# Another order of the helper calls on four engines of an eight-core Mamba-2, ternary-FFN, RWKV-style attention and mixture-of-experts kernel

### What is the reference?

```
for i in range(2):                                  # two Mamba-2 layers
    u = layernorm(h) * ln_w + ln_b
    z, xBC, dt = split(u @ in_proj.T)               # 256, 384, 4
    xBC = silu(causal_conv4(xBC) + conv_b); dt = softplus(dt + dt_bias)
    state = exp(dt * A) * state + (dt * x) B        # per token, 4 heads
    y = state . C + D * x
    h = rmsnorm(y * silu(z)) * rms_w @ out_proj.T + h
x = layernorm(x + h)
x = layernorm(x + ternary_ffn(x))                   # 128 -> 512 -> 128, exact gelu
x = layernorm(x + rwkv_attention(x))                # 1024 channels, running sums over time
x = layernorm(x + moe(x))                           # 16 experts, 4 chosen within 2 of 4 groups
```

### What was edited?

Every helper and every wait stays word for word. Only the four lists of calls are in another order. The diff's core, with the parts that matter below:

```diff
 # gpsimd
-            gated_wout(0)
             diagonal(0)
+            diagonal(1)
             steps(0)
-            fade(0)
             steps(1)
-            diagonal(1)
             steps(2)
             steps(3)
+            gated_wout(0)
             masked(0)
             decayed(0)
-            gated_wout(1)
+            decayed(1)
             masked(1)
             fade(1)
...
             steps(4)
             steps(5)
+            steps(6)
+            decayed(4)
             masked(4)
+            gated_wout(1)
+            steps(7)
             fade(4)
-            decayed(4)
-            steps(6)
+            fade(5)
+            decayed(5)
             masked(5)
...
+            decayed(10)
             fade(9)
+            decayed(11)
             fade(10)
-            decayed(10)
             masked(10)
+            steps(12)
+            fade(11)
             masked(11)
-            add_input(1)
...
-            masked(12)
             decayed(13)
-            fade(12)
             masked(13)
-            steps(15)
+            ffn_input(0)
             fade(13)
-            decayed(14)
+            add_input(1)
             masked(14)
-            ffn_input(0)
-            fade(14)
             hidden_squares(0, 0)
             hidden_squares(0, 1)
+            decayed(14)
+            fade(14)
 # tensor
             turn_in(0)
+            project_dt(0)
             project_x(0, 0)
-            project_dt(0)
...
-            differences(10)
-            chunk_front(10)
-            turn_y(8)
-            turn_in(3)
-            chunk_back(9)
             project_x(3, 0)
+            project_dt(3)
+            project_x(3, 1)
+            project_x(3, 2)
             project_out(8)
-            project_x(3, 1)
-            project_dt(3)
-            chunk_front(11)
+            differences(11)
             turn_y(9)
-            differences(11)
-            project_x(3, 2)
+            project_z(3, 0)
+            project_z(3, 1)
             chunk_back(10)
-            project_z(3, 0)
             project_out(9)
-            project_z(3, 1)
-            chunk_back(11)
-            turn_y(10)
             differences(12)
             chunk_front(12)
+            turn_y(10)
+            chunk_back(11)
             project_out(10)
...
-            stay_warm(5, flat4(p_diff), G)
             x2_turn(0)
...
+            keys(1, 1)
+            stay_warm(5, flat4(p_diff), G)
+            x2_turn(1)
             keys(2, 0)
+            gather(0, 0)
...
             att_start()
             stay_warm(12, turns[1])
+            stay_warm(4, turns[1])
             att_out(0)
...
             att_out(7)
-            stay_warm(4, turns[1])
             route_in()
...
             experts_in(4)
+            stay_warm(2, flat4(p_diff))
             experts_in(5)
...
             comb_turn()
-            stay_warm(2, flat4(p_diff))
             comb_spread(0)
 # vector
-            ternary(0)
-            chunk_front(10)
-            low_rows()
-            chunk_back(9)
-            residual(8)
-            convolution(3, 0, 0)
-            softplus_in(3)
-            convolution(3, 0, 1)
-            convolution(3, 1, 0)
-            chunk_front(11)
-            convolution(3, 1, 1)
-            softplus_out(3)
-            convolution(3, 1, 2)
-            convolution(3, 2, 0)
-            convolution(3, 0, 2)
-            chunk_back(10)
-            convolution(3, 2, 1)
-            residual(9)
-            convolution(3, 2, 2)
-            chunk_back(11)
-            chunk_front(12)
+            chunk_front(11)
+            chunk_back(9)
+            softplus_in(3)
+            convolution(3, 0, 0)
+            softplus_out(3)
+            convolution(3, 0, 1)
+            residual(8)
+            convolution(3, 0, 2)
+            convolution(3, 1, 0)
+            convolution(3, 2, 0)
+            convolution(3, 1, 1)
+            convolution(3, 2, 1)
+            convolution(3, 1, 2)
+            convolution(3, 2, 2)
+            chunk_back(10)
+            residual(9)
+            chunk_front(12)
+            chunk_back(11)
...
             x2_norm(1)
-            clip_weights(2, 0)
-            clip_weights(2, 1)
             take_own(1)
...
             mix_own()
+            clip_weights(2, 0)
+            mix_keys(1)
...
             den_own(3)
+            out_own(0)
+            scan_own(7)
             den_own(4)
-            scan_own(7)
-            out_own(0)
```

More of the change, by code:

```diff
@@ L439, in _ @@
             steps(5)
+            steps(6)
+            decayed(4)
             masked(4)
+            gated_wout(1)
+            steps(7)
             fade(4)
-            decayed(4)
-            steps(6)
+            fade(5)
+            decayed(5)
             masked(5)
-            steps(7)
-            decayed(5)
-            fade(5)
             decayed(6)
             masked(6)
-            add_input(0)
             fade(6)
@@ L455, in _ @@
             decayed(7)
+            add_input(0)
             fade(7)
@@ L830, in _ @@
             stay_warm(5, p_out)
+            differences(1)
+            project_x(1, 1)
             project_dt(1)
+            chunk_front(0)
             project_x(1, 0)
-            differences(1)
-            chunk_front(0)
             project_x(1, 2)
-            project_x(1, 1)
             chunk_front(1)
@@ L840, in _ @@
             differences(2)
+            turn_y(0)
             chunk_back(1)
+            project_out(0)
+            differences(3)
             chunk_front(3)
-            turn_y(0)
-            differences(3)
-            project_out(0)
+            turn_y(1)
             chunk_back(2)
-            turn_y(1)
+            project_out(1)
             project_z(1, 0)
-            project_out(1)
             project_z(1, 1)
@@ L951, in _ @@
             keys(1, 0)
-            gather(0, 0)
             ffn_up(1, 0)
             ffn_up(1, 1)
-            keys(1, 1)
+            values_turn(0)
             ffn_up(1, 2)
@@ L1240, in _ @@
             affine(0)
+            softplus(0)
             rates()
+            leave(0, 0)
+            leave(0, 2)
+            leave(0, 1)
             rstd(1)
-            leave(0, 0)
-            softplus(0)
-            leave(0, 1)
-            leave(0, 2)
             decays(0)
@@ L1275, in _ @@
             silu_z(1, 1)
+            take_y(2)
             silu_x0(1)
-            take_y(2)
             tables("natural_log_exp")
             gated_rstd(2)
+            squares(3)
             between(4)
             take_y(3)
-            squares(3)
+            decays(1)
             gated_rstd(3)
-            decays(1)
+            pair_rows()
+            between(5)
             rstd(2)
-            between(5)
             affine(2)
+            leave(2, 0)
+            squares(4)
+            gated_rstd(4)
@@ L1288, in _ @@
+            take_y(4)
+            softplus(2)
             between(6)
-            squares(4)
+            leave(2, 2)
             leave(2, 1)
-            softplus(2)
-            take_y(4)
-            gated_rstd(4)
-            high_rows()
-            leave(2, 2)
+            between(7)
             squares(5)
-            between(7)
             gated_rstd(5)
-            leave(2, 0)
             take_y(5)
+            between(8)
+            squares(6)
+            gated_rstd(6)
             tables("silu")
@@ L1302, in _ @@
             silu_bc(2)
-            squares(6)
+            silu_x0(2)
+            silu_x1(2)
+            take_y(6)
             silu_z(2, 0)
-            silu_x0(2)
-            take_y(6)
             silu_z(2, 1)
-            silu_x1(2)
             tables("natural_log_exp")
-            between(8)
-            gated_rstd(6)
+            decays(2)
             squares(7)
-            decays(2)
+            between(9)
             gated_rstd(7)
             take_y(7)
-            between(9)
@@ L1317, in _ @@
-            rstd(3)
-            pair_rows()
-            between(10)
             squares(8)
             gated_rstd(8)
+            rstd(3)
             affine(3)
+            between(10)
             take_y(8)
             leave(3, 0)
+            softplus(3)
             leave(3, 1)
-            take_y(9)
-            softplus(3)
+            leave(3, 2)
             squares(9)
             between(11)
-            leave(3, 2)
             gated_rstd(9)
             tables("silu")
+            take_y(9)
@@ L1333, in _ @@
             silu_x1(3)
+            silu_bc(3)
+            silu_x0(3)
             silu_z(3, 0)
-            silu_bc(3)
             silu_z(3, 1)
+            tables("natural_log_exp")
+            take_y(10)
+            between(12)
             squares(10)
-            silu_x0(3)
-            take_y(10)
-            tables("natural_log_exp")
             gated_rstd(10)
-            between(12)
+            squares(11)
+            between(13)
+            take_y(11)
             decays(3)
-            squares(11)
@@ L1864, in _ @@
```

(2 more changed lines are left out.)

326 lines of the change are left out of this document (164 added, 162 removed).

### What does the profiler show before the change?

The page is one execution under the profiler, slowest core; times in us unless marked ns, Lnnn a source line. Parts: engine busy times, 40 slices in busy tenths (PEclk is TensorE's granted clock), DMA queues, the critical chain, the costliest instruction groups (busy, mean ns, idle before and its releaser), DMA issues.

```text
span 225.5 us, 3741 instructions; the slowest of 8 cores (222.3 to 225.5 us)
## 1 busy us (share of the span) xinstructions
PE 196.2 (87%) x1094; PEld 154.1 (68%) x1094; DVE 173.1 (77%) x440; ACT 134.1 (59%) x328; POOL 112.7 (50%) x132
## 2 busy tenths in 40 slices
PE   7599999999898999499999979999999591398791
PEld 3257678877687768378779837877779491396581
DVE  6459799797998799976958973585678789966953
ACT  3256978947688669475656358544767304746620
POOL 0166298866655917548967046400365495201800
PEclk9758999999999999969999999999999998579998
DMA  5999900000000000000000000000000000000000
GB/s 122 333 303 243 308 15 4 0 1 3 1 0 3 0 0 1 1 3 0 0 3 0 4 0 0 1 0 3 0 0 4 0 0 0 1 3 0 0 0 23
DMA packets 3802, 7.81 MB, mean 35 GB/s; under 512 B 1523, under 2 KB 1779, under 8 KB 3655
## 3 DMA queue, kind: packets, MB, share of 16 engines
q1 hardware_dynamic: 3783, 7.58, 11.5%
HBM read 7.45 MB, written 0.13 MB: 34 GB/s over the span
## 4 chain that ended last, share of the span: by engine, by line
PE 51%; DVE 27%; issue 10%; POOL 4%; DMA 3%; ACT 2%; SPq 1%; DVEq 1%; POOLq 0%; ACTq 0%
PE p_diff L578 6%; DVE acc L1498 5%; PE p_y L608 4%; PE turn L555 3%; DMA row<-in_row 3%; DVE run L1724 2%; PE p_ds L612 2%; PE p_out L630 2%; PE turn L716 2%; PE p_ds L765 2%; POOL w L383 2%; PE p_y L603 2%; PE p_y L601 2%; PE turn L571 2%; POOL w L389 2%
## 5 line engine op out<-in xcount | busy, mean ns | idle before, releaser
L1498 DVE SCALAR_TENSOR_TENSOR acc<-pre,par,acc 128x512 f32<-128x512 f32 x36 | 34.8, 991 | 1.8 <-ACT acc L1089 1.6
L320 POOL TENSOR_TENSOR mt<-gm,L 128x512 f32<-128x512 f32 x16 | 21.8, 1362 | 10.4 <-DVE gm L1508 8.1
L312 POOL TENSOR_TENSOR st<-a,cst 128x512 f32<-128x512 f32 x16 | 18.6, 1177 | 15.2 <-PE p_diff L578 9.2
L383 POOL TENSOR_TENSOR w<-w,val 128x512 f32<-128x512 f32 x8 | 10.5, 1316 | 26.3 <-DVE w L1712 26.3
L578 PE MATMUL p_diff<-st,cst 128*128 128x512 f32 x32 | 17.6, 632 | 0.1
L1724 DVE TENSOR_TENSOR_SCAN run<-keep,w 128x514 f32<-128x514 f32 x8 | 12.9, 1607 | 5.8 <-POOL w L383 5.8
L555 PE MATMUL turn<-u,win 128*128 128x512 f32 x24 | 15.0, 726 | 2.6 <-ACT u L1068 2.6
L608 PE MATMUL p_y<-xdt,mt 128*128 128x64 f32 x128 | 16.1, 269 | 0.0
L608 PEld LDWEIGHTS p_y<-xdt,mt 128*128 128x128 f32 x128 | 15.6, 192 | 0.0
L1127 ACT ACT_TABLE_LOAD x12 | 15.4, 1283 | 0.2
L338 POOL TENSOR_TENSOR faded<-state,decay 128x256 f32<-128x256 f32 x14 | 9.6, 688 | 9.0 <-DVE state L1534 8.6
(11 more groups left out here) (296 smaller groups left out, 584.6 us busy)
## 6 DMA issues: line engine op xcount, KB each, us to landing
watt<-in_watt SPq DMA_DIRECT2D x1, 1536.0 KB
win<-in_win SPq DMA_DIRECT2D x2, 322.0 KB, 6.4
x<-in_x SPq DMA_DIRECT2D x2, 256.0 KB, 4.7
wvn<-in_wvn SPq DMA_DIRECT2D x1, 512.0 KB
wo<-in_wo SPq DMA_DIRECT2D x1, 512.0 KB
gproj<-in_gproj SPq DMA_DIRECT2D x1, 512.0 KB
uproj<-in_uproj SPq DMA_DIRECT2D x1, 512.0 KB
dproj<-in_dproj SPq DMA_DIRECT2D x1, 512.0 KB
```

The source lines that it names most:

```text
L312: v.tensor_tensor(st[g % 2][:, :, :], a[n % 2][:, c, :].unsqueeze(2).broadcast_to([P, NH, Q]), tri.unsqueeze(1).broadcast_to([P, NH, Q]), ...
L320: v.tensor_tensor(mt[g % 2][:, :, :], gm[g % 2][:, :].unsqueeze(1).broadcast_to([P, NH, Q]), L[g % 2][:, :, :], ALU.mult).then_inc(mt_read ...
L1498: v.scalar_tensor_tensor(acc[:, j, :], pre[n % 2][:, j, k:k + TT], par[:, l, w:w + 1], acc[:, j, :], ALU.mult, ALU.add).then_inc(conv_step ...
```

### What were the times without the change?

| | us |
|---|---|
| median of 3 runs (lowest, highest) | 227.55 (227.17, 227.97) |
| the profiled execution | 227.32 |
| span of its slowest core, core 2 | 225.5 |
| spans of the 8 cores | 222.3 to 225.5 |
| busy: PE, DVE, ACT, POOL | 196.2, 173.1, 134.1, 112.7 |

### What was expected?

From 30 to 180 us PE works almost without a break, DVE hardly less full, so time comes from PE's gaps, half clock and stay_warm. Terms 0 + 1.0 + 3.7 + 0.1 + 1.5 + 1.0 - 0.7 = 6.6 us give 221.0; range 215.5 to 228.2.

### Did it help?

The edit saved 2.6% of the run time.

The changed kernel takes 222.36 us, median of 5 executions, against 227.55 for the kernel before in the same session. The ratio is 0.974 (95% interval 0.970 to 0.978); two of the five, at 234.3 and 238.2 us, in which the cores of one die took longer at a lower clock, are left out of it. The profiled execution took 221.6 us with spans of 215.8 to 219.8 us on its eight cores. The forecast was 221.0.

The account below looks back on a forecast made before the run.

Parts of the forecast that it names:

- Start: Start of the kernel: the new order gains nothing, as PE's projections cover it; bounds gain 2, loss 1 us.
- Tiles 0 to 2: PE's gaps for late residuals won, 1.5 us, less 0.5 lost: net gain 1.0 us; bounds -2.6 and +2.2.
- Tile 3: PE's 3.00 us gap before chunk_back(11) and half-clock loss go, 1.0 taken back: gain 3.7 us; bounds 0 and 4.7.
- the port: Tile 3: POOL's add_input(1) contends with DVE for SBUF; moved back, it leaves only steps(12), 1.03 us, to hit the taps.
- The term for the clock: Tile 3: PE's loss at half clock from 97 to 101 us, together 1.7 us, is won back.
- Chunks 12 to 15 and the first FFN half: Leaving stay_warm gains about 0.9, POOL's ffn_input and squares lose about 0.8: net 0.1 us; bounds -1.5 and +2.2.
- Second half, keys, own tokens: Second FFN half gains 1.0, own tokens 0.5 through an earlier start, their port sum unchanged; bounds together -2 and +3 us.
- att_out: att_out's 28 instructions leave half clock, with 16 stay_warm ahead and a shorter gap: gain 1.0 us; bounds 0 and 1.2.
- Last stage: Removed stay_warm behind att_out and comb_turn may drop the clock at experts_out: loss 0.7 us, a third of 2.0; bounds 0 and 2.0.
- C: Rival, slower: POOL's list stalls at fade(4), fade(11), fade(13), up to 2.6 us each; 232 us; chance 0.14 (over 228.2).
- D: Rival: clock falls fully in the last stage and before x2_turn(0); 224.0 us; chance 0.22 shared with the given-back rival.
- B: Rival, more: own-token stage also loses its waits (+3 bound), last stage keeps its clock; 217.6 us; chance 0.14 (under 217.5).

Follow-up runs that it names:

- e7: Changed kernel with POOL's add_input(1) moved from behind fade(13) to ahead of steps(12): 219.88 us, ratio 0.970 to the kernel before.
- e8: Kernel before with add_input(1) alone moved from behind masked(11) to behind masked(14): 227.75 us, ratio 1.002 to the kernel before.
- e4: Changed kernel with the five-group stay_warm ahead of x2_turn(0) again instead of x2_turn(1): 222.93 us, ratio 0.981 to the kernel before.
- e5: Changed kernel with DVE's scan_own(0) to (6) each right behind its clip_own: 225.37 us, ratio 0.992 to the kernel before.
- e2: Changed kernel with the two stay_warm groups of experts_in back behind comb_turn: 220.31 us, ratio 0.971 to the kernel before.
- e1: Changed kernel with four stay_warm groups again between att_out(7) and route_in: 219.98 us, ratio 0.968 to the kernel before.
- c2: Changed kernel with the edits of e1 and e7 together: 219.21 us, ratio 0.963 to the kernel before.
- c3: c2 with two of the five stay_warm groups ahead of x2_turn(1) moved ahead of keys(0, 1): 219.63 us, ratio 0.965 to the kernel before.
- e3: Changed kernel with POOL's decayed(14) ahead of the two hidden_squares of the first FFN half: 220.70 us, ratio 0.971 to the kernel before.
- c4: c2 with e2's edit and stay_warm groups put into PE's waits around x2_turn(0): 217.52 us, ratio 0.959 to the kernel before.

### Why was the prediction right, and where it was not?

The total, 6.6 us, came to 6.0 in the mean span and 5.7 in the profiled time. The median time ended 1.4 us over the forecast, well inside the range. The terms were less good than their sum, and that it came so close is in part luck: one term gave 1.9 us more than forecast, and three gave 1.5, 0.7 and 0.4 less.

- **Start**, 0: held (0.1).
- **Tiles 0 to 2**, 1.0: 1.3 on comparable marks. No experiment took this term apart.
- **Tile 3**, 3.7: 3.4 on comparable marks. Both reasons hold: PE's own work covers the wait (argued from the traces), and the port. e7 and e8 price the port at 0.9 and 1.0 us. The term for the clock, 1.7, was mis-sized: it was 1.0. The signs named for it came: no gap, clock 1.00 behind it, the taps at 876 ns for 991. own_block(0) was to start 5 us sooner; it was 3.9 (150.1 for 153.9, means), for what the next term lost.
- **Chunks 12 to 15 and the first FFN half**, +0.1: it was -1.4, inside the bound of -1.5. The failed step is the list of what POOL got there. I counted ffn_input and the squares, 0.8, and left out add_input(1), which I had moved there myself for tile 3. e7 prices its place at 2.3 us, clock included. The second part that missed is the 0.9 for the stay_warm that leaves: e4 puts its cost there at 1.8, to the good.
- **Second half, keys, own tokens**, 1.5: it was 3.4. The 1.0 for the second half came to 0.4, since the clock fell ahead of x2_turn(1) on every core, a fall that the prediction did not name; where it stayed out (20.89 in e7, 21.96 before), 1.1 is there. The 0.5 for the own tokens came to 3.0. The step that failed reads that the own-token stage has the same sum in either order. The port sum is nearly the same; DVE's idle time is not. I saw the handing over of blocks and did not look at what DVE does between clip_own and scan_own. e5 shows that this is the term: 5.1 us hang on it.
- **att_out**, 1.0: 0.6. The clock held; part of that block had been hidden behind out_own. Whether the four more stay_warm or the shorter gap kept the clock was not tried.
- **Last stage**, -0.7: it was -1.4, the mechanism as named, in another place and oftener. I priced a fall at experts_out on a third of the cases. It came at experts_in, at 1.2 GHz on all cores, right behind the wait that the four groups had covered. "The two stay_warm among experts_in cost nothing: the 1.79 us of idle cover them" was wrong in this kernel, 0.8 by e2, since PE was late for want of clock and the idle time was gone; it is right in e1.

Of the rivals, C did not come. POOL stalled 5.26 us at fade(11), but nothing behind it was late for PE. Part of D is what the changed kernel has: the clock falls in the last stage and, on half of the cores, ahead of x2_turn(0). The own-token bound of B came as well.

### What carries over to other kernels?

Between two engines that hand a block back and forth, look at what the first does between handing over and needing it back; one independent operation there was worth 0.7 us a block (5.1 us for seven), if it is about as long as the other engine's (1.2 us here): a gate_own of 0.28 us in that place left 1.09 of the 1.3 us of wait. An operation moved away from a crowded place is to be priced at the place where it lands, not only where it leaves. Filler matmuls belong in the waits that are there in the order as it is, in pieces no longer than each; taken out of a bare wait of 1.8 to 2 us they left a fall behind it on all eight cores of the changed kernel and on seven of e4, and the fall was paid by other instructions. A fall that filler prevents in one place can come in the next (c2, c3), so the stages are to be summed.

### What was not expected of the hardware?

- **The same program, two clocks.** In the changed kernel four cores were at half clock ahead of x2_turn(0) and four were not. e1 and e2 have the same lists up to there, and in them it was six and five cores, not the same ones. The waits ahead of the fall, 1.07 and 0.33 us, were the same. Behind att_out's 1.8 and 0.5 us all eight fell in the changed kernel; in e3, e4, e5 and e7 some fell there, some later and for less time. What decides stays open. The Trainium skill (TensorE: Matmul & The Clock Gate, What's actually happening) has the throttled state as the default that activity lifts; e1, e4 and c4 agree, in that the granted clock was 1.00 behind waits into which work was put (e1, and c4 on seven cores) and 0.50 on seven cores behind the wait from which it was taken (e4).
- **A single-input operation waits for POOL too.** The prediction spoke of operations of DVE with both inputs in SBUF. In the own-token stage a TENSOR_SCALAR with one tensor input has a mean of 409 ns in e5 and of 781 in the changed kernel, where it runs beside POOL's operations (the eight of L1717, core 0). DVE and then POOL of the changed kernel, core 0:

```profile
159.12 2.29 DVE L1724 TENSOR_TENSOR_SCAN run<-keep,w 128x514 f32<-128x514 f32 x1
161.33 0.73 DVE L1712 TENSOR_SCALAR w<-w 128x512 f32<-128x512 f32 x2
161.99 1.27 DVE L1717 TENSOR_SCALAR er<-er 128x256 f32<-128x256 f32 x1
```

```profile
158.88 1.45 POOL L389 TENSOR_TENSOR w<-run,w 128x512 f32<-128x512 f32 x1
161.81 2.49 POOL L383 TENSOR_TENSOR w<-w,val 128x512 f32<-128x512 f32 x2 [1.49 <-DVE w L1712]
```

The L1717 at 161.99, which takes 0.27 us beside an idle POOL, lasts 1.27, until just after POOL's first operation of 161.81 is over (163.10); the scan of 159.12 lasts 2.29 us, 1.23 when alone. The Trainium skill (GPSIMD Engine Reference, Key points) names a performance mode of VectorE with two ports beside the two SBUF inputs as what contends; by that rule, the trace agrees in the wait; which mode L1717 ran in, no row shows.
